# Layer 2's edge attention in one pass over groups of eight tiles

## What was changed

`gnn2_spread` and `gnn2_weigh` go, with the tensors `SD` and `ex`. `gnn2_sum` now takes the stored one-hots, the edges' scores `U` and the nodes' scores and maxima `sd`, and goes over 55 groups of eight tiles, unrolled. SyncE loads a group's one-hots into a ring of four; gathers take their offsets straight from the header and fill a ring of three groups. TensorE turns the one-hots of group g+2 between the sums of group g and spreads the scores of group g+1 ahead of them. DVE copies the turned one-hots out, forms the scores of a group in four operations, and weighs two heads of all eight tiles in one; ScalarE takes the exponentials of a group and weighs the other two heads. ScalarE and DVE write into `Wt`, a ring of two groups.

```diff
-def gnn2_spread(nc, C, hdr, blk_i, sd, SD):
...
-def gnn2_weigh(nc, U, SD, ex):
...
-def gnn2_sum(nc, C, hdr, blk_i, table, ex, acc):
+def gnn2_sum(nc, C, hdr, blk_i, table, onehots, U, sd, acc):
+    B = 8
+    H = B // 2
+    NG = NT // B
+    W = 2 * NH
...
+        OH = ph.ring("OH", 4, [128, B * P])
+        OT = ph.ring("OT", 2, [P, B * 128])
+        G = ph.ring("G", 3, [128, B * D])
+        x = ph.ring("x", 2, [128, B * NH])
+        Wt = ph.ring("Wt", 2, [128, B * S2])
+        pT, pD, pS = ph.ps("pT", 2), ph.ps("pD", 2), ph.ps("pS", RP)
...
+            @block.sync
+            def _(sp):
+                for g in range(NG):
+                    if g >= 4:
+                        sp.wait_ge(s_mm, B * (g - 3))
+                    sp.dma_start(OH[g % 4][:], onehots[g]).then_inc(s_oh[g % 4], 16)
 
             @block.gpsimd
             def _(pool):
+                for g in range(NG):
+                    if g >= 3:
+                        pool.wait_ge(s_wa, B * (g - 2))
+                        pool.wait_ge(s_wd, g - 2)
+                    pool.nop(nofuse=True)
+                    for t in range(B):
+                        k = g * B + t
+                        pool.indirect_dma_start(out=G[g % 3][:, t * D:(t + 1) * D], out_offset=None, in_=table,
+                                                in_offset=bass.IndirectOffsetOnAxis(
+                                                    ap=hdr[:, k * HB + SRC:k * HB + SRC + 1].bitcast(I32), axis=0)
+                                                ).then_inc(s_g[g % 3], 16)
 
             @block.scalar
             def _(act):
+                for g in range(NG):
+                    act.wait_ge(s_x, g + 1)
+                    if g >= 2:
+                        act.wait_ge(s_mm, B * (g - 1))
+                    act.activation(weighted(g)[:, :, NH * HD:S2], x[g % 2][:].rearrange("p (t h) -> p t h", h=NH),
+                                   ACT.Exp).then_inc(s_ex, 1)
+                    act.wait_ge(s_ex, g + 1)
+                    act.wait_ge(s_g[g % 3], 16 * B * (g // 3 + 1))
+                    for t in range(B):
                         for h in range(NH // 2):
+                            last = act.activation(weighted(g)[:, t, h * HD:(h + 1) * HD], gathered(g)[:, t, h, :], ACT.Copy,
+                                                  scale=weighted(g)[:, t, NH * HD + h:NH * HD + h + 1])
+                        last.then_inc(s_wa, 1)
+
+            @block.tensor
+            def _(pe):
+                regs = [pe.alloc_register(f"sum2_spread{u}") for u in range(B)]
+
+                def turn(g, half):
+                    if half == 0:
+                        pe.wait_ge(s_oh[g % 4], 16 * (g // 4 + 1))
+                    if g:
+                        pe.wait_ge(s_ot, 2 * g - 1 + half)
+                    for t in range(H):
+                        last = pe.transpose(pT[half][0:P, t * 128:(t + 1) * 128], onehot(g, half * H + t), C["ident"][:])
+                    last.then_inc(s_tr, 1)
+
+                def bring(g):
+                    blocks = blocks_of(pe, regs, blk_i, g * B)
+                    pe.wait_ge(s_ot, 2 * g + 2)
+                    if g >= 2:
+                        pe.wait_ge(s_x, g - 1)
+                    for t in range(B):
+                        last = pe.matmul(spread(g)[:, t, :], OT[g % 2][:, t * 128:(t + 1) * 128],
+                                         sd[:, ds(blocks[t] * W, W)], start=True, stop=True)
+                    last.then_inc(s_sp, 1)
+
+                def sums(g, t):
+                    k = g * B + t
+                    if t == 0:
+                        pe.wait_ge(s_wd, g + 1)
+                        pe.wait_ge(s_ex, g + 1)
+                    pe.wait_ge(s_wa, k + 1)
+                    if k >= RP:
+                        pe.wait_ge(s_acc, k + 1 - RP)
+                    pe.matmul(pS[k % RP][0:P, 0:S2], onehot(g, t), weighted(g)[:, t, :], start=True, stop=True).then_inc(s_mm, 1)
+
+                for g in range(2):
+                    for half in range(2):
+                        turn(g, half)
+                    if g == 0:
+                        bring(0)
+                for g in range(NG):
+                    if g + 1 < NG:
+                        bring(g + 1)
+                    for t in range(B):
+                        sums(g, t)
+                        if t in (2, 5) and g + 2 < NG:
+                            turn(g + 2, t // 3)
 
             @block.vector
             def _(v):
+                ch = Chain(v, s_ch)
+                regs = [v.alloc_register(f"sum2_block{u}") for u in range(B)]
+
+                def turned(g, half):
+                    v.wait_ge(s_tr, 2 * g + half + 1)
+                    if g >= 2:
+                        v.wait_ge(s_sp, g - 1)
+                    v.tensor_copy(OT[g % 2][:, half * H * 128:(half + 1) * H * 128], pT[half][0:P, :]).then_inc(s_ot, 1)
+
+                def scores(g):
+                    x3 = x[g % 2][:].rearrange("p (t h) -> p t h", h=NH)
+                    v.wait_ge(s_sp, g + 1)
+                    if g >= 2:
+                        v.wait_ge(s_ex, g - 1)
+                    ch(v.tensor_tensor(x3, spread(g)[:, :, 0:NH], U[:, g * B * NH:(g + 1) * B * NH].rearrange(
+                        "p (t h) -> p t h", h=NH), ALU.add))
+                    ch(v.scalar_tensor_tensor(x3, x3, 0.2, x3, ALU.mult, ALU.max))
+                    ch(v.tensor_tensor(x3, x3, spread(g)[:, :, NH:W], ALU.subtract))
+                    v.tensor_scalar(x3, x3, 0.0, None, ALU.min).then_inc(s_x, 1)
+
+                def weigh(g):
                     h = NH // 2
+                    v.wait_ge(s_ex, g + 1)
+                    v.wait_ge(s_g[g % 3], 16 * B * (g // 3 + 1))
+                    v.tensor_tensor(weighted(g)[:, :, h * HD:NH * HD].rearrange("p t (h f) -> p t h f", f=HD),
+                                    gathered(g)[:, :, h:NH, :],
+                                    weighted(g)[:, :, NH * HD + h:S2].unsqueeze(3).to_broadcast([128, B, NH - h, HD]),
+                                    ALU.mult).then_inc(s_wd, 1)
+
+                def add(g, t, b):
+                    k = g * B + t
+                    v.wait_ge(s_mm, k + 1)
+                    if k:
+                        v.wait_ge(s_acc, k)
+                    a = acc[:, ds(b * S2, S2)]
+                    v.tensor_tensor(a, pS[k % RP][0:P, 0:S2], a, ALU.add).then_inc(s_acc, 1)
+
+                for g in range(2):
+                    for half in range(2):
+                        turned(g, half)
+                    if g == 0:
+                        scores(0)
+                weigh(0)
+                for g in range(NG):
+                    blocks = blocks_of(v, regs, blk_i, g * B)
+                    if g + 1 < NG:
+                        scores(g + 1)
+                    for t in range(B):
+                        add(g, t, blocks[t])
+                        if t in (3, 6) and g + 2 < NG:
+                            turned(g + 2, t // 4)
+                    if g + 1 < NG:
+                        weigh(g + 1)
+                v.wait_ge(s_acc, NT)
 
 
@@ -2505,9 +2466,7 @@
         gnn2_prepare(nc, tab, smax)
         gnn2_maxima(nc, C, hdr, blk_i, tscore, sorted_rows, eat, U, smax)
         gnn2_own(nc, tab, smax, sd, acc)
-        gnn2_spread(nc, C, hdr, blk_i, sd, SD)
-        gnn2_weigh(nc, U, SD, ex)
-        gnn2_sum(nc, C, hdr, blk_i, table, ex, acc)
+        gnn2_sum(nc, C, hdr, blk_i, table, onehots, U, sd, acc)
         gnn2_update(nc, acc, brow, X)
 
 
```

More of the change, by code:

```diff
@@ L2370, in _, with gathered, weighted, spread @@
                 act.activation(own[:], own[:], ACT.Exp).then_inc(s_e, 1)
-def gnn2_sum(nc, C, hdr, blk_i, table, ex, acc):
-    R = 8
+def gnn2_sum(nc, C, hdr, blk_i, table, onehots, U, sd, acc):
[3 more added lines that the diff above has]
+    W = 2 * NH
     RP = 4
     with Phase(nc, "sum2") as ph:
[L2378 to L2385, removed]
-        with nc.Block() as block:
+        s_oh = ph.sems_of("oh", 4)
+        s_tr, s_ot, s_sp, s_ch, s_x, s_ex, s_wa, s_wd, s_mm, s_acc = (
+            ph.sem(n) for n in ("tr", "ot", "sp", "ch", "x", "ex", "wa", "wd", "mm", "acc"))
+        s_g = [ph.pool_dma_sem(f"g{i}") for i in range(3)]
+        OH = ph.ring("OH", 4, [128, B * P])
[4 more added lines that the diff above has]
+        pT, pD, pS = ph.ps("pT", 2), ph.ps("pD", 2), ph.ps("pS", RP)
+        def gathered(g):
+            return G[g % 3][:].rearrange("p (t h f) -> p t h f", h=NH, f=HD)
+        def weighted(g):
+            return Wt[g % 2][:].rearrange("p (t s) -> p t s", s=S2)
+        def spread(g):
+            return pD[g % 2][:, 0:B * W].rearrange("p (t w) -> p t w", w=W)
+        def onehot(g, t):
+            return OH[g % 4][:, t * P:(t + 1) * P]
+        with nc.Block() as block:
+            @block.sync
[4 more added lines that the diff above has]
+                    sp.dma_start(OH[g % 4][:], onehots[g]).then_inc(s_oh[g % 4], 16)
```

(54 more changed lines are left out.)

## The program it belongs to

```python
x_proj = (x @ lin_W.T).reshape(n, HEADS, OUT_DIM)
s_src = jnp.einsum('nhd,hd->nh', x_proj, att_src)
s_dst = jnp.einsum('nhd,hd->nh', x_proj, att_dst)
att = s_src[src] + s_dst[dst]
e_proj = (ea @ lin_edge_W.T).reshape(-1, HEADS, OUT_DIM)
att = att + jnp.einsum('ehd,hd->eh', e_proj, att_edge)
att = jnp.where(att >= 0, att, NEG_SLOPE * att)
seg_max = jax.ops.segment_max(att, dst, num_segments=n)
exps = jnp.exp(att - seg_max[dst])
denom = jax.ops.segment_sum(exps, dst, num_segments=n)
alpha = exps / (denom[dst] + 1e-12)
m = x_proj[src] * alpha[:, :, None]
out = jax.ops.segment_sum(m, dst, num_segments=n)
```

## The kernel as it stood

| | before |
| --- | --- |
| device time, median of 3 | 8047.19 us (8033.72 to 8060.12) |
| the profiled execution: own time, span | 8069.41 us, 8067.8 us |
| mean granted TensorE clock | 0.702 |
| busy: PE, DVE, ACT, POOL | 67%, 50%, 37%, 40% |

### Its profile

The page is one execution under the profiler, slowest core; times in us unless marked ns, Lnnn a source line. Parts: engine busy times, 40 slices in busy tenths (PEclk is TensorE's granted clock), DMA queues, the critical chain, the costliest instruction groups (busy, mean ns, idle before and its releaser), DMA issues. The chain is left out here.

```text
span 8067.8 us, 97673 instructions
## 1 busy us (share of the span) xinstructions
PE 5429.0 (67%) x18184; PEld 3658.9 (45%) x18185; DVE 4073.6 (50%) x10852; ACT 2959.1 (37%) x9262; POOL 3242.9 (40%) x3234
## 2 busy tenths in 40 slices
PE   1004664754765777499477779777799689988455
PEld 1002443433433334366355569433577466666324
DVE  7215775035556554411278863677312455555653
ACT  1004553103443442233156652565333343344220
POOL 4777772113773773011356630677000244444000
PEclk8556665887887886599755555666799665555677
DMA  3104222313553442200120000234000132223000
GB/s 107 34 13 55 51 49 37 98 53 107 173 173 94 122 122 56 104 29 30 45 21 1 1 1 0 83 105 98 12 12 8 54 93 91 90 92 91 9 6 19
DMA packets 442854, 492.32 MB, mean 61 GB/s; under 512 B 262939, under 2 KB 337622, under 8 KB 442599
## 3 DMA queue, kind: packets, MB, share of 16 engines
q0 software_dynamic: 146816, 293.58, 14.4%
q1 hardware_dynamic: 295785, 196.01, 8.6%
HBM read 393.03 MB, written 96.14 MB: 61 GB/s over the span
## 5 line engine op out<-in xcount | busy, mean ns | idle before, releaser
L1174 POOL DMA_INDIRECT conv_G<-table,hdr x880 | 833.0, 947 | 491.3 <-issue 223.1
L2816 POOL DMA_INDIRECT sum_G<-table,hdr x440 | 492.8, 1120 | 1324.8 <-POOLq L62 767.0
L1265 PE MATMUL conv_pS<-conv_G,conv_OH 128*125 128x256 f32 x1760 | 639.1, 461 | 359.5 <-issue 192.9
L2138 PE MATMUL max_pS<-ident,max_msk 128*125 128x128 f32 x1760 | 526.1, 455 | 174.4 <-ACT max_msk L2123 160.8
L1232 DVE TENSOR_TENSOR g_acc<-conv_pS,g_acc 125x256 f32 x880 | 373.3, 424 | 506.3 <-PE conv_pS L1265 500.3
L1265 PEld LDWEIGHTS conv_pS<-conv_G,conv_OH 128*125 128x125 f32 x1760 | 310.8, 212 | 682.3 <-issue 332.1
L2396 POOL DMA_INDIRECT sum_G<-table,sum_cur x440 | 416.6, 947 | 473.8 <-ACT sum_cur L2412 341.9
L1201 ACT ACTIVATE conv_G<-conv_G,hdr 128x256 f32<-128x256 f32 x880 | 426.1, 504 | 425.3 <-DMA conv_G<-table,hdr 422.9
L2106 POOL DMA_INDIRECT max_G<-tscore,max_cur x440 | 415.0, 943 | 340.0 <-ACT max_cur L2126 136.8
L2138 PEld LDWEIGHTS max_pS<-ident,max_msk 128*125 128x125 f32 x1760 | 402.1, 318 | 298.6 <-DVE max_top L2172 145.7
L2878 PE MATMUL sum_pS<-sum_M,sum_OH 128*125 128x256 f32 x880 | 482.6, 647 | 78.7 <-issue 74.5
(11 more groups left out here) (542 smaller groups left out, 11744.3 us busy)
## 6 DMA issues: line engine op xcount, KB each, us to landing
onehots<-conv_OH SPq DMA_DIRECT2D x55, 500.0 KB, 3.1
sum_OH<-onehots SPq DMA_DIRECT2D x55, 500.0 KB, 3.6
exp_w<-in_L_ffn_w SPq DMA_DIRECT2D x16, 1024.0 KB
f_W<-in_L_ffn_W SPq DMA_DIRECT2D x16, 1024.0 KB
conv_G<-table,hdr POOLq DMA_INDIRECT x880, 2.8
hidden<-conv_hs SPq DMA_DIRECT2D x55, 256.0 KB, 2.8
sum_hid<-hidden SPq DMA_DIRECT2D x55, 256.0 KB, 4.0
table<-g_acc SPq DMA_DIRECT2D x15, 625.0 KB
```

Source lines behind the costliest of these rows:

```text
L1174: pool.indirect_dma_start(out=G[u][:], out_offset=None, in_=table, in_offset=bass.IndirectOffsetOnAxis(ap=hdr[:, k * HB + SRC:k * HB + SRC ...
L1265: pe.matmul(pS[k % RP][0:P, 0:D], OH[g % 2][:, u * P:(u + 1) * P], G[u][:], start=True, stop=True).then_inc(s_mm, 1)
L2138: last = pe.transpose(pS[u % RP][0:P, h * 128:(h + 1) * 128], msk[u % 4][:, h * P:(h + 1) * P], C["ident"][:])
L2816: pool.indirect_dma_start(out=G[g % 3][:, t * GW:t * GW + D], out_offset=None, in_=table, in_offset=bass.IndirectOffsetOnAxis(ap=hdr[:, k ...
```

## A guess before measuring

TensorE was taken to bound the merged stage: 55 groups x 11.3 us = 620 us, plus some 13 us at the start, 633 us against 878. Saving 245 us gives 7800 us, range 7733 to 7885.

## Timing with the edit

| | before | after |
| --- | --- | --- |
| device time, median (range) | 8053.65 us (8033.72 to 8085.07) | 7775.88 us (7745.72 to 7801.74) |
| the profiled execution: own time, span | 8069.41 us, 8067.8 us | 7801.74 us, 7800.1 us |
| mean granted TensorE clock | 0.702 | 0.717 |
| layer 2's spreading, weighing and sums | 878 us | 589 us |

What follows compares the result with a forecast made beforehand.

Steps and rivals of the forecast that it cites:

- The sums' stage of before is paced by GpSimd: Layer 2's sums: a 947 ns gather plus 0.30 us of issue, 1.25 us a tile, 550 us for 440 tiles.
- Spreading costs TensorE 5.5 us a group of eight tiles at the lower clock: Merged stage, TensorE: a group's transposes and spreading matmuls at 0.69 us a tile, 8 x 0.69 = 5.5 us.
- the sums 7.0: Merged stage, TensorE: sums at about 0.88 us for 260 columns at the lower clock, from layer 3's matmuls, 7.0 us a group.
- TensorE's clock will be about 0.57: Merged stage: granted clock between layer 3's 0.58 and the old sums' 0.68 expected about 0.57, so 11.3 us a group.
- GpSimd's floor: Merged stage: gathers still 1.25 us apart with offsets read from the header, 10.0 us a group of eight, 550 us in all.
- The prediction's own alternative: Merged stage: if GpSimd's floor holds throughout, the stage takes 565 us and the kernel 7735 us; no separate chance given.
- Some 13 us until the first group has its rows: Start of the merged stage: some 13 us added to the 620 us of 55 groups.
- DVE stays hidden: Merged stage: DVE needs about 7.5 us a group, eight additions of 0.43 us and the rest in wide operations.
- 245 us saved, 7800 us: Layer 2's attention falls from 878 to 633 us, the whole kernel to 7800 us; faster was given 0.95.
- between 565 and 700 us: Merged stage: 565 us if GpSimd's floor holds throughout, 700 us (kernel 7870 us) if the clock stays at 0.50.

## Review

### Why the prediction was right in its total and wrong in what sets the pace

The main cause of the 278 us is that the spreading and weighing of layer 2's attention, 315 us during which GpSimd gathered nothing, now run under the gathers of the sums, which take nearly as long as before (570 us from first to last, 550 before). With the two put apart again, and all else of the change kept, the kernel took 8022.31 us against 8056.41 us of the kernel before, ratio 0.9965, and its two stretches were 284 and 581 us; merged they are 589.

- *The sums' stage of before is paced by GpSimd, 1.25 us a gather, 550 us in all, and the gathers stay.* Right. In the merged stage GpSimd waits 0.6 us for others. With half of the gathers left out the stage fell from 589 to 491 us; with the spreading left out it stayed at 585.
- *Spreading costs TensorE 5.5 us a group of eight tiles at the lower clock, the sums 7.0, together 12.5.* Near: spreading as a pass of its own took 284 us for 55 groups, 5.2 us each, at a granted clock of 0.50. No run has the sums at 0.50, but 12.5 x 0.50/0.81 = 7.7 us is near the 8.2 us a group for which TensorE was busy in the merged stage at 0.81.
- *TensorE's clock will be about 0.57, so TensorE and not GpSimd sets 11.3 us a group, 620 us.* This is the step that failed. The granted clock was 0.81, TensorE was busy for 450 of 589 us, and the group took 10.4 us, GpSimd's time (8 x 1.297 us). The prediction took the clock from layer 3's loop (0.58) because it is built the same way, and the clock did not carry over. Nor does 11.3 follow from 0.57: 12.5 x 0.50/0.57 is 11.0, which would have made the forecast stage some 17 us shorter. What sets the clock was not settled. The runs give 0.50 for spreading alone although TensorE was busy for 282 of 284 us, 0.68 for the old sums tile by tile, 0.74 to 0.75 for the sums in groups of eight, 0.81 with spreading between them, and 0.88 for that same mix with half of the gathers left out.
- *GpSimd's floor is 10.0 us a group, since layer 3's gathers too start 1.25 us apart.* Right for an undisturbed GpSimd, 0.4 us low for this kernel. Of the gathers that start during DVE's 1.22 us multiplication of two SBUF operands, 43 of 440 were held up until its end, 20.7 us in all; with that multiplication moved to ScalarE, the gathers took 549 us instead of 570 and the stage, from its first gather, 569 us instead of 587. The prediction's own alternative, 565 us for a stage held by GpSimd alone, is nearly met by that kernel. The effect stood in the trace of the kernel before: the two gathers of layer 3's loop that the prediction read were undisturbed ones. Over the loop a gather took 1120 ns on average; 161 of the 440 took more than 1.0 us, 77 us in all over 0.946 us each, and every one of them began inside a DVE operation with two SBUF operands:

```profile
L2816 POOL DMA_INDIRECT sum_G<-table,hdr x440 | 492.8, 1120 | 1324.8 <-POOLq L62 767.0
...
7008.60 1.75 DVE L2908 TENSOR_TENSOR sum_tmp<-sum_G,hdr 128x1536 f32<-128x1536 f32 x1
...
7009.80 1.36 POOL L2816 DMA_INDIRECT sum_G<-table,hdr  x1 [0.30 <-issue]
```

- *Some 13 us until the first group has its rows.* A stage paced by gathers pays at its end instead, with 16 us from the last gather to the last addition.
- *DVE stays hidden with about 7.5 us a group.* It stays hidden, with 352 us busy over 55 groups, 6.4 us each. But TensorE waits for its copies in the next limit, 8.9 us a group with half of the gathers left out.
- *245 us saved, 7800 us.* The stage saved 289 us, 44 more than forecast: 589 us instead of 633. That the total, 7775.88 us, lies only 24 us below 7800 and inside 7733 to 7885 is in part luck. The range was wide enough for a stage paced by either engine. The step that failed would have been 68 us off (633 against 565), but a stage held by GpSimd was itself 24 us longer than its forecast of 565. The two profiled executions differ by 268 us only, mainly since layer 3's loop, the same code, took 1106 us in the one before and 1130 us in the one after. In the traces of four variants of the kernel after it took 1117, 1124, 1117 and 1107 us, at granted clocks of 0.56 to 0.58, so that the difference is scatter and not shown to belong to the change of layer 2.

On the held-up gathers the Trainium skill bears, page "SBUF — State Buffer". Its section "Who interferes with whom" says that a DVE instruction with two SBUF inputs contends with a GpSimd instruction that reads SBUF, and its section "Summary: rules for kernel authors" that the second one to issue is fully blocked until the first finishes. The trace agrees where DVE was first: the gather reads its offsets from the header in SBUF, and the 43 that started inside the multiplication, up to its last 0.2 us, were held up until its end. It does not agree where the gather was first: in 45 cases the gather had begun 0.01 to 0.91 us earlier, and the multiplication took 1.21 to 1.25 us as always. The measurement decides: here a gather under way did not hold up the multiplication.

### What to carry to other kernels

Look for the engine whose instructions follow each other at their own fixed interval (here 0.95 us and 0.30 us of issue) with no wait for others, even if its busy share is only 7 tenths; a phase during which that engine stands still is what fusion can win, and cheaper work in the other engines won almost nothing here (13 us of 878). When work moves under such a stage, the others need only stay below its interval, so treat a clock taken from another loop as a bound and not as a value: here it alone decided between 565 and 700 us. Take the mean of the pacing instruction over a whole loop, not from two of its instances, and look at it again after the fusion, since a wide DVE operation on two SBUF operands beside GpSimd's gathers cost 18 us.

### What the hardware showed that was not expected

- A granted clock of 0.81 with TensorE busy for 76% of the stage, beside 0.50 with TensorE busy for 99% of a pass made of 128-column transposes and 8-column matmuls (282 of 284 us). The busy share of a stretch alone did not tell its clock.
- An indirect gather of 128 rows keeps its interval of 1.25 us whether its offsets were copied to a tile of their own or are read from the header, and with the DMA engines moving 103 or 152 GB/s, as long as it does not begin inside a long DVE operation with two SBUF operands.
- A gather that starts inside a 128x1024 multiplication of two SBUF operands ends about 0.8 us after it (1.98 us for one that started 0.07 us into it); one that is under way, even for 0.01 us only, when the multiplication begins takes its usual 0.95 us.
- The same matmuls of layer 1's last projection took 637 ns on average in one trace and 391 ns in another, though the code up to there is the same. The whole projection took 85 us at a granted clock of 0.50 in five of six traces and 46 us at 0.97 in the sixth. That is 38 of the 48 us by which all that follows came earlier there: a single time of the whole kernel does not resolve changes of 50 us, the length of the stage does.
